# Attend's side rows gathered into a small ring of their own and added by DVE

## The chip, the cores and the metric

One core of a Trainium2 chip runs the whole kernel. The metric is the device time of one execution in microseconds (us), lower is better. TensorE is called PE, VectorE DVE, ScalarE ACT, GpSimd POOL and SyncE SP.

## The reference, cut to what matters

Four graph layers run over 50000 nodes of 128 floats and 50000 edges, sorted by destination. The change touches the second half of the first layer:

```python
h = relu(_ln(x @ W1 + b1, g1, bt1))
ef = concatenate([h[row], h[col]], axis=1)
edge_weights = sigmoid(relu(ef @ We1 + be1) @ We2 + be2)[:, 0]
aggr = segment_sum(edge_weights[:, None] * h[row], col, num_segments=n)
gate = sigmoid(concatenate([h, aggr], axis=-1) @ Wg + bg)
h_new = gate * aggr + (1.0 - gate) * h
return _ln(h_new, g2, bt2)
```

An edge's `ef @ We1 + be1` is the sum of a row that belongs to its source and a row that belongs to its destination, so both are made once for each node, and an edge only needs the sum of two gathered rows.

## The kernel before, in words

The kernel is a row of phases with a barrier of all engines between them: setup, route, enter, attend, weigh, sage, close, relate. Enter writes two tables to HBM: `node0`, 256 floats a node (h, and h times the upper half of We1 plus be1), and `nodeq`, 128 floats a node (h times the lower half of We1). Attend reads them.

Edges come in 392 tiles of 128 (the end is padding), four tiles to a group ("quad"): `EG` = 98 groups, `Q` = 4. Everything runs from the last nodes to the first, and the destinations are denser at low numbers, so the last node blocks need the most edge groups. In attend the engines do this:

- POOL (`Scored.gathers`, line 988) gathers 128 rows of 1 KB for each tile from `node0` into a ring of 64 tiles, that is 16 groups (`QUADS`, line 972). Before group k goes into a place that was used, POOL waits until PE has consumed what lay there (`half_done` against a value from the table `gate`, line 995). Two groups behind (`BEHIND`), `add_side` (line 1009) waits for those rows and gathers `nodeq`'s rows of 512 B by destination with `compute_op=ALU.add` on to the second half of the same rows. Once the adds of group k have landed, POOL increments `rows_done` (line 1021; the last one line 1007).
- DVE (`score_quad`, line 1029) waits for `rows_done` and for ACT's work on the group before, then makes one score a row for each of the four tiles: relu, times We2, summed (line 1038, four instructions). It scores the groups that the next slice needs and then makes the slice's picks (line 865, two instructions).
- ACT (`scale_quad`, line 1042) makes the sigmoid (line 1048) and scales the source rows in the ring in place (line 1052).
- PE (`products`, line 1104) works through 98 slices of 8 pairs of edge tile and node tile: for each pair a matmul of picks by ring rows into the sums (line 1116) and one for the degrees (line 1114). Then it handles one block of 512 nodes: lines 1379 and 910, the gate's matmuls (1385, 1386), and transposes (1181, 1400). How many slices and groups come before each block is read from tables (`pace`, `quads`), since it depends on the data.
- DVE's part of a block: the mix (lines 1292 and 1294, the first of which waits for PE's transposes of line 1400), statistics (1188, 1191), scale and skip (1304, 1307, 1317), and for every fourth block, twice, a chain of 13 small instructions for the scales (1198 to 1211).

Each engine runs one instruction stream; an order between engines exists only by semaphores. POOL's waits and increments stand in its one stream with the gathers.

Of the kernel before, what the change touches and what calls it, by code (L numbers as in the profile page):

```python
# [19 lines left out]
ALU = mybir.AluOpType  # L20
# [3 lines left out]
P = 128  # L24
D = 128
Q = 4
# [5 lines left out]
EG = -(-E // GROUP)  # L32
# [8 lines left out]
RING = 64  # L41
# [5 lines left out]
class Group:  # L47
# [5 lines left out]
    def __init__(self, number, slot, turn, parts, reverse=False):  # L53
        self.n, self.slot, self.turn, self.parts = number, slot, turn, parts
        self.half = slot % 2
        self.row = ((NG - 1) * GROUP + number * -GROUP) if reverse else number * GROUP
# [744 lines left out]
class Merge:  # L801
# [22 lines left out]
    def gathers(self, pl):  # L824

        last = N // P
        for u in range(last + 1):
            t = last - u
            if u >= RING and u % 8 == 0:
                over = max(t - 7, 0) + RING  # L830
                gate = pl.value_load(self.c["gate"][0:1, over:over + 1], min_val=2, max_val=2 * SLICES)  # L831
                pl.wait_ge(self.half_done, gate)
                pl.sem_inc(self.passed, 1)  # L833
            pl.indirect_dma_start(  # L834
                out=self.ring[:, (t % RING) * D:(t % RING + 1) * D], out_offset=None, in_=self.table[:, :],
                in_offset=bass.IndirectOffsetOnAxis(ap=self.index[:, t:t + 1], axis=0)).then_inc(self.gathered[u % 8], 16)
            if u >= 7:
                pl.wait_ge(self.gathered[(u - 7) % 8], 16 * ((u - 7) // 8 + 1))
                pl.sem_inc(self.rows_done, 1)  # L839
        for u in range(last - 6, last + 1):  # L840
            pl.wait_ge(self.gathered[u % 8], 16 * (u // 8 + 1))
            pl.sem_inc(self.rows_done, 1)  # L842
# [125 lines left out]
class Scored(Merge):  # L968
# [1 line left out]


    QUADS = RING // Q
    BEHIND = 2

    def __init__(self, ph, c, table, side):
        super().__init__(ph, c, table, ring=False)
        self.side_table = side
        self.ring = ph.sb("ring", [P, RING * 2 * D])
        self.z = ph.sb("z", [P, Q, D])
        self.score = ph.sb("score", [P, Q])  # L980
        self.att = ph.sb("att", [P, Q])
        self.degrees = ph.ps("degrees", (P, GROUP))
        self.added = ph.sems("added", 4)
        self.score_done = ph.sem("score_done")
        self.att_done = ph.sem("att_done")
        self.quad_done = ph.sem("quad_done")

    def gathers(self, pl):

        for k in range(EG):  # L990
            g = EG - 1 - k
            if k >= self.QUADS:
                over = Q * (g + self.QUADS)
                gate = pl.value_load(self.c["gate"][0:1, over:over + 1], min_val=2, max_val=2 * SLICES)
                pl.wait_ge(self.half_done, gate)
                pl.sem_inc(self.passed, 1)
            for q in range(Q):
                t = g * Q + q
                pl.indirect_dma_start(  # L999
                    out=self.ring[:, (t % RING) * 2 * D:(t % RING + 1) * 2 * D], out_offset=None, in_=self.table[:, :],  # L1000
                    in_offset=bass.IndirectOffsetOnAxis(ap=self.c["gidx"][:, t:t + 1], axis=0)).then_inc(self.gathered[k % 4], 16)
            if k >= self.BEHIND:
                self.add_side(pl, k - self.BEHIND)
        for k in range(EG - self.BEHIND, EG):
            self.add_side(pl, k)
        pl.wait_ge(self.added[(EG - 1) % 4], 16 * Q * ((EG - 1) // 4 + 1))
        pl.sem_inc(self.rows_done, 1)

    def add_side(self, pl, k):

        pl.wait_ge(self.gathered[k % 4], 16 * Q * (k // 4 + 1))
        pl.sem_inc(self.passed, 1)
        for q in range(Q):
            t = (EG - 1 - k) * Q + q
            pl.indirect_dma_start(  # L1015
                out=self.ring[:, (t % RING) * 2 * D + D:(t % RING + 1) * 2 * D], out_offset=None, in_=self.side_table[:, :],
                in_offset=bass.IndirectOffsetOnAxis(ap=self.c["qidx"][:, t:t + 1], axis=0),
                compute_op=ALU.add).then_inc(self.added[k % 4], 16)
        if k >= 1:
            pl.wait_ge(self.added[(k - 1) % 4], 16 * Q * ((k - 1) // 4 + 1))  # L1020
            pl.sem_inc(self.rows_done, 1)

    def places(self, k):


        g = k * -1 + (EG - 1)
        return (g % self.QUADS) * (Q * 2 * D)

    def score_quad(self, dve, k):

        at = self.places(k)
        if not isinstance(k, int):
            dve.wait_ge(self.score_done, k)
        dve.wait_ge(self.rows_done, k + 1)
        if not isinstance(k, int):
            dve.wait_ge(self.att_done, k)
        for q in range(Q):
            last = dve.scalar_tensor_tensor(self.z[:, q], self.ring[:, bass.ds(at + (q * 2 + 1) * D, D)], 0.0, self.c["We2"][:, :], ALU.max, ALU.mult,
                                            accum_out=self.score[:, q:q + 1])
        last.then_inc(self.score_done, 1)  # L1040

    def scale_quad(self, act, k):

        at = self.places(k)
        if not isinstance(k, int):
            act.wait_ge(self.quad_done, k)
        act.wait_ge(self.score_done, k + 1)
        act.activation(self.att[:, :], self.score[:, :], ACT.Sigmoid, bias=self.c["be2"][:, 0:1]).then_inc(self.att_done, 1)
        act.wait_ge(self.att_done, k + 1)
        for q in range(Q):  # L1050
            rows = self.ring[:, bass.ds(at + q * 2 * D, D)]
            last = act.activation(rows, rows, ACT.Copy, scale=self.att[:, q:q + 1])
        last.then_inc(self.quad_done, 1)
# [889 lines left out]
```

## Time and profile before

| | |
|---|---|
| median of 3 runs | 5579.91 us (5573.49 to 5583.15) |
| the profiled execution's own time | 5586.17 us |
| its span, first to last instruction | 5584.2 us |
| busy, share of the span | PE 79%, DVE 51%, ACT 46%, POOL 53% |
| DMA, mean over the span | 171 GB/s |
| mean granted TensorE clock | 0.885 of full speed |

The profile is one execution. Busy times don't hold waits, branches and the issuing of ordinary DMAs, so an engine can be the last one with a busy share well below 100%; the gathers on POOL, which it issues by making descriptors, do count as busy. In the lines below, the name after `<-` in brackets or behind an idle time is what ended that idle time.

### The profile page before, as it was taken

Reading aid. Unit: us, or ns where it says so; the run is one execution under the profiler, and the core shown is the slowest. Engines: PE = TensorE matmul, PEld = TensorE weight load, DVE = VectorE, ACT = ScalarE, POOL = GpSimd, SP = SyncE. Lnnn points to the kernel's source line nnn. Section 1 sums busy time; section 2 is a strip of 40 time slices with the busy share of each in tenths; the row PEclk is TensorE's granted clock in tenths of the full one; section 3 lists DMA queues with packets and bytes.
Section 4 is the critical chain, followed back from the end, with each engine's and each line's share of the span. In section 5 each row is a group of like instructions: output and inputs, shape, how many; then the busy total and the mean of one; then the engine's idle time right before and its main releaser. Section 6 shows DMA issues by size and latency. Waiting matters only on the chain. (4 is left out here: it accounts for less than half of the span.)

```text
span 5584.2 us, 104588 instructions
## 1 busy us (share of the span) xinstructions
PE 4391.5 (79%) x21706; PEld 3070.5 (55%) x21707; DVE 2870.6 (51%) x10305; ACT 2541.7 (46%) x5981; POOL 2946.7 (53%) x2871
## 2 busy tenths in 40 slices
PE   1999488777777426667599999997889998769997
PEld 1888354444445325556566677774444444436665
DVE  3999267676776357778623333333333333313333
ACT  1999345455555234544333333333666666440000
POOL 3777588756788827346562223464312233507577
PEclk9999788787787558888899999998999999888898
DMA  3777446555555435555454444444878887647664
GB/s 70 268 274 272 122 106 159 139 134 131 138 136 130 89 89 152 152 147 155 123 149 122 121 124 128 134 122 125 291 274 286 287 291 276 219 184 210 192 198 126
DMA packets 1047375, 955.36 MB, mean 171 GB/s; under 512 B 79698, under 2 KB 883590, under 8 KB 1047054
## 3 DMA queue, kind: packets, MB, share of 16 engines
q1 hardware_dynamic: 921294, 771.59, 43.1%
q0 software_dynamic: 125760, 180.64, 14.4%
q14 instruction: 259, 2.12, 0.1%
q8 instruction: 62, 1.02, 0.1%
HBM read 413.83 MB, written 538.11 MB: 170 GB/s over the span
## 5 line engine op out<-in xcount | busy, mean ns | idle before, releaser
L834 POOL DMA_INDIRECT close_ring<-t_mix,const_gidx x391 | 385.8, 987 | 732.4 <-PE close_sums L905 548.7
L834 POOL DMA_INDIRECT norm_ring<-t_h,const_gidx x391 | 385.3, 985 | 632.5 <-PE norm_sums L905 477.4
L1795 PE MATMUL close_pr<-const_Wrel,close_hT 128*128 128x512 f32 x1568 | 706.2, 604 | 0.0
L1015 POOL DMA_INDIRECT attend_ring<-t_nodeq,const_qidx x392 | 625.3, 1595 | 119.4 <-issue 117.6
L834 POOL DMA_INDIRECT weigh_ring<-t_h,const_gidx x391 | 382.0, 977 | 381.8 <-PE weigh_sums L905 167.8
L1765 ACT ACTIVATE close_hr<-close_pr 128x512 f32<-128x512 f32 x784 | 468.3, 597 | 230.0 <-PE close_pr L1795 228.9
L834 POOL DMA_INDIRECT relate_ring<-t_hr,const_ridx x391 | 389.6, 996 | 300.8 <-ACTq L125 137.8
L999 POOL DMA_INDIRECT attend_ring<-t_node,const_gidx x392 | 404.9, 1033 | 248.8 <-issue 110.6
L1795 PEld LDWEIGHTS close_pr<-const_Wrel,close_hT 128*128 128x128 f32 x1568 | 297.1, 195 | 339.6 <-issue 333.5
L1116 PE MATMUL attend_sums<-attend_ring,attend_pick 128*128 x1568 | 433.9, 426 | 0.1
L905 PE MATMUL weigh_sums<-weigh_ring,weigh_pick 128*128 x1568 | 261.9, 335 | 216.6 <-DVE weigh_pick L861 164.0
L1615 ACT ACTIVATE norm_fT<-norm_pf,const_bns 128x512 f32<-128x512 f32 x196 | 152.7, 779 | 487.5 <-PE norm_pf L1628 485.4
L1116 PEld LDWEIGHTS attend_sums<-attend_ring,attend_pick 128*128 128x128 f32 x1568 | 349.9, 275 | 42.8 <-issue 0.4
L905 PEld LDWEIGHTS weigh_sums<-weigh_ring,weigh_pick 128*128 128x128 f32 x1568 | 240.2, 240 | 234.1 <-issue 232.9
L1650 PE MATMUL norm_po<-const_W,norm_fT 128*128 128x256 f32 x1568 | 356.0, 380 | 11.0 <-issue 7.0
L1114 PE MATMUL attend_degrees<-const_one,attend_pick 128*128 128x1 bf16 x784 | 150.7, 192 | 255.0 <-DVE attend_pick L865 249.2
L1650 PEld LDWEIGHTS norm_po<-const_W,norm_fT 128*128 128x128 f32 x1568 | 296.2, 190 | 100.1 <-issue 58.4
L1584 DVE COPY norm_agT<-norm_pT 128x512 f32<-128x512 f32 x98 | 67.8, 692 | 549.0 <-PE norm_pT L1181 545.9
L1751 DVE COPY close_hT<-close_pT 128x512 f32<-128x512 f32 x98 | 67.8, 692 | 514.6 <-PE close_pT L1181 514.6
L905 PE MATMUL close_sums<-close_ring,close_pick 128*128 x1568 | 221.3, 299 | 138.4 <-issue 117.0
L905 PEld LDWEIGHTS close_sums<-close_ring,close_pick 128*128 128x128 f32 x1568 | 202.0, 209 | 208.8 <-issue 208.8
L1217 ACT ACTIVATE weigh_ag<-weigh_sums,const_rdt 128x128 f32<-128x128 f32 x392 | 112.1, 369 | 398.9 <-PE weigh_sums L910 398.8
(251 smaller groups left out, 9927.9 us busy)
## 6 DMA issues: line engine op xcount, KB each, us to landing
t_hr<-close_hr SPq DMA_DIRECT2D x97, 2048.0 KB
t_node<-enter_hp SPq DMA_DIRECT2D x97, 512.0 KB
t_h3T<-close_hT SPq DMA_DIRECT2D x98, 256.0 KB, 5.6
relate_hT<-t_h3T SPq DMA_DIRECT2D x98, 256.0 KB
enter_x<-in_x_dram SPq DMA_DIRECT2D x97, 256.0 KB
t_xb<-enter_xb SPq DMA_DIRECT2D x97, 256.0 KB, 2.4
t_nodeq<-enter_hq SPq DMA_DIRECT2D x97, 256.0 KB
attend_h<-t_node SPq DMA_DIRECT2D x97, 256.0 KB
```

What stands on the lines that cost most here:

```text
L834: pl.indirect_dma_start(out=self.ring[:, (t % RING) * D:(t % RING + 1) * D], out_offset=None, in_=self.table[:, :], in_offset=bass.Indirec ...
L905: last = te.matmul(self.sums[:, bass.ds(out, P)], self.pick[:, k], self.ring[:, bass.ds(row, D)], start=False, stop=False, skip_group_chec ...
L999: pl.indirect_dma_start(out=self.ring[:, (t % RING) * 2 * D:(t % RING + 1) * 2 * D], out_offset=None, in_=self.table[:, :], in_offset=bass ...
L1015: pl.indirect_dma_start(out=self.ring[:, (t % RING) * 2 * D + D:(t % RING + 1) * 2 * D], out_offset=None, in_=self.side_table[:, :], in_of ...
L1114: te.matmul(self.degrees[:, bass.ds(tile, 1)], self.pick[:, k].bitcast(BF16)[:, 1::2], self.c["one"][:, :], start=False, stop=False, skip_ ...
L1116: last = te.matmul(self.sums[:, bass.ds(out, P)], self.pick[:, k], self.ring[:, bass.ds(row * 2, D)], start=False, stop=False, skip_group_ ...
L1217: last = act.activation(out[:, k, q], m.bank(g)[:, q * D:(q + 1) * D], ACT.Copy, scale=c["rdt"][:, bass.ds(g.tile + q, 1)])
L1584: dve.tensor_copy(agT[:, g.slot(2)], pT[:, :]).then_inc(agT_done, 1)
L1615: act.activation(fT[:, g.slot(2), k], pf[:, :], ACT.Relu, bias=c["bns"][:, 2 + k:3 + k], scale=c["bns"][:, k:k + 1]).then_inc(f_done, 1)
L1650: last = te.matmul(po[:, q * 2 * D:(q + 1) * 2 * D], fT[:, g.slot(2), k, q * P:(q + 1) * P], c["W2"][:, k, :], start=k == 0, stop=k == 1)
L1765: act.activation(hr[:, g.slot(4), j // 2, (j % 2) * 4 * D:(j % 2 + 1) * 4 * D], pr[j % 3][:, :], ACT.Copy).then_inc(piece_moved, 1)
L1795: te.matmul(pr[j % 3][:, :], hT[:, g.slot(4), (j // 2) * P:(j // 2 + 1) * P], c["Wrel"][:, (j % 2) * 4:(j % 2 + 1) * 4, :].rearrange("p r ...
```

## The change

The side rows get a ring of their own, `side`, with places for `SIDE` = 4 groups (8 KB a partition). POOL gathers them there without an add, right behind the group's source rows. Before it does so for group k (from the fifth on), it waits on a new semaphore, `side_free`, until DVE has added group k - 4. The signal that group k - 1 is ready is given behind group k's side gathers. `add_side`, `BEHIND` and the four semaphores `added` go. DVE adds ring and side rows of a group into `z` with one instruction of 128 x 512, which increments `side_free`, drains, and scores from `z` in place.

```diff
-    BEHIND = 2
+    SIDE = 4
...
+        self.side = ph.sb("side", [P, self.SIDE * Q * D])
...
-        self.added = ph.sems("added", 4)
+        self.side_free = ph.sem("side_free")
...
-            if k >= self.BEHIND:
-                self.add_side(pl, k - self.BEHIND)
-        for k in range(EG - self.BEHIND, EG):
-            self.add_side(pl, k)
-        pl.wait_ge(self.added[(EG - 1) % 4], 16 * Q * ((EG - 1) // 4 + 1))
+            if k >= self.SIDE:
+                pl.wait_ge(self.side_free, k + 1 - self.SIDE)
+                pl.sem_inc(self.passed, 1)
+            for q in range(Q):
+                t = g * Q + q
+                pl.indirect_dma_start(
+                    out=self.side[:, t % (Q * self.SIDE) * D:(t % (Q * self.SIDE) + 1) * D], out_offset=None, in_=self.side_table[:, :],
+                    in_offset=bass.IndirectOffsetOnAxis(ap=self.c["qidx"][:, t:t + 1], axis=0)).then_inc(self.gathered[k % 4], 16)
+            if k >= 1:
+                pl.wait_ge(self.gathered[(k - 1) % 4], 32 * Q * ((k - 1) // 4 + 1))
+                pl.sem_inc(self.rows_done, 1)
+        pl.wait_ge(self.gathered[(EG - 1) % 4], 32 * Q * ((EG - 1) // 4 + 1))
         pl.sem_inc(self.rows_done, 1)
...
     def places(self, k):
...
-        return (g % self.QUADS) * (Q * 2 * D)
+        return (g % self.QUADS) * (Q * 2 * D), (g % self.SIDE) * (Q * D)
+
+    def rows(self, at, lo):
+        return self.ring[:, bass.ds(at, Q * 2 * D)].rearrange("p (q w) -> p q w", w=2 * D)[:, :, lo:lo + D]
...
+        dve.tensor_tensor(self.z[:, :, :], self.rows(at, D), self.side[:, bass.ds(beside, Q * D)]
+                          .rearrange("p (q w) -> p q w", w=D), ALU.add).then_inc(self.side_free, 1)
+        dve.drain()
         for q in range(Q):
-            last = dve.scalar_tensor_tensor(self.z[:, q], self.ring[:, bass.ds(at + (q * 2 + 1) * D, D)], 0.0, self.c["We2"][:, :], ALU.max, ALU.mult,
+            last = dve.scalar_tensor_tensor(self.z[:, q], self.z[:, q], 0.0, self.c["We2"][:, :], ALU.max, ALU.mult,
```

## Rows read from the trace of the kernel before

**Rows 1.** Busy time by window: PE, PEld, DVE, ACT, POOL, then PEclk, DMA share, GB/s
```profile
614.75:1411.70 796.95, 583.60 (x2473) 364.99 (x2471) 508.80 (x2032) 375.43 (x902) 567.01 (x432) 0.79 0.54 128
1411.70:1984.10 572.40, 380.95 (x1635) 254.23 (x1633) 333.01 (x1414) 256.25 (x661) 463.20 (x352) 0.72 0.53 121
```
**Rows 2.** The page's costliest groups: busy us, mean ns of one, idle before
```profile
L1015 POOL DMA_INDIRECT attend_ring<-t_nodeq,const_qidx x392 | 625.3, 1595 | 119.4 <-issue 117.6
...
L834 POOL DMA_INDIRECT weigh_ring<-t_h,const_gidx x391 | 382.0, 977 | 381.8 <-PE weigh_sums L905 167.8
...
L999 POOL DMA_INDIRECT attend_ring<-t_node,const_gidx x392 | 404.9, 1033 | 248.8 <-issue 110.6
```
**Rows 3.** POOL in order of time: start, duration, instruction, idle before it
```profile
614.75 1.03 POOL L999 DMA_INDIRECT attend_ring<-t_node,const_gidx  x1 [31.33 <-POOLq L128]
616.08 0.95 POOL L999 DMA_INDIRECT attend_ring<-t_node,const_gidx  x1 [0.30 <-issue]
...
1411.73 1.00 POOL L999 DMA_INDIRECT attend_ring<-t_node,const_gidx  x1 [22.02 <-PE attend_sums L1116]
...
1901.70 1.53 POOL L1015 DMA_INDIRECT attend_ring<-t_nodeq,const_qidx  x1 [0.30 <-issue]
```
**Rows 4.** Waits from 1100 to 1500, 1500 to 1830, 1830 to 2010: total, times, longest
```profile
PE attend_degrees L1114 <- DVE attend_pick L865: 43.9, 15, 7.0
...
DVE attend_d L1292 <- PE attend_pgt L1400: 27.1, 10, 5.2
...
PE attend_degrees L1114 <- DVE attend_pick L865: 41.2, 16, 7.2
...
DVE attend_d L1292 <- PE attend_pgt L1400: 5.5, 3, 2.6
...
DVE attend_z L1038 <- POOLq L1021: 91.3, 10, 11.7
```
**Rows 5.** DVE in order of time: the first scoring instruction of five groups
```profile
663.98 0.29 DVE L1038 SCALAR_TENSOR_TENSOR attend_z<-attend_ring,const_We 128x128 f32<-128x128 f32 x1 [11.60 <-POOLq L1021]
...
1616.86 0.29 DVE L1038 SCALAR_TENSOR_TENSOR attend_z<-attend_ring,const_We 128x128 f32<-128x128 f32 x1 [0.93 <-issue]
...
1835.23 0.29 DVE L1038 SCALAR_TENSOR_TENSOR attend_z<-attend_ring,const_We 128x128 f32<-128x128 f32 x1 [0.75 <-issue]
...
1905.35 0.29 DVE L1038 SCALAR_TENSOR_TENSOR attend_z<-attend_ring,const_We 128x128 f32<-128x128 f32 x1 [11.68 <-POOLq L1021]
...
1984.13 0.29 DVE L1038 SCALAR_TENSOR_TENSOR attend_z<-attend_ring,const_We 128x128 f32<-128x128 f32 x1 [6.50 <-POOLq L1007]
```
**Rows 6.** DVE in order of time: two 128x512 instructions with a drain between
```profile
1305.10 0.69 DVE L1292 TENSOR_TENSOR attend_d<-attend_pgt,attend_d 128x512 f32<-128x512 f32 x1 [0.34 <-issue]
1305.90 0.69 DVE L1294 TENSOR_TENSOR attend_d<-attend_d,attend_h 128x512 f32<-128x512 f32 x1
```
**Rows 7.** DVE and PE in order of time: first and last of the walk
```profile
782.92 0.69 DVE L1292 TENSOR_TENSOR attend_d<-attend_pgt,attend_d 128x512 f32<-128x512 f32 x1 [4.61 <-PE attend_pgt L1400]
...
1620.71 0.18 PE L1114 MATMUL attend_degrees<-const_one,attend_pick 128*128 128x1 bf16 x1 [3.67 <-DVE attend_pick L865]
```
**Rows 8.** Instructions on tile z up to 1616.5: duration min/median/max, first and last start
```profile
L1038 DVE SCALAR_TENSOR_TENSOR attend_z<-attend_ring,const_We x236: 277/288/344, 639.6 to 1603.6; 128x128 f32<-128x128 f32 x118
```
**Rows 9.** DVE and POOL in order of time at 833 us
```profile
833.49 0.69 DVE L1294 TENSOR_TENSOR attend_d<-attend_d,attend_h 128x512 f32<-128x512 f32 x1
833.63 1.37 POOL L999 DMA_INDIRECT attend_ring<-t_node,const_gidx  x1 [0.30 <-issue]
```
**Rows 10.** DVE in order of time: three groups' scores and one slice's picks
```profile
1302.13 0.29 DVE L1038 SCALAR_TENSOR_TENSOR attend_z<-attend_ring,const_We 128x128 f32<-128x128 f32 x1 [4.65 <-issue]
...
1315.96 0.29 DVE L1038 SCALAR_TENSOR_TENSOR attend_z<-attend_ring,const_We 128x128 f32<-128x128 f32 x1 [0.92 <-issue]
...
1317.30 1.29 DVE L865 TENSOR_TENSOR attend_pick<-const_iota,const_near 128x512 f32<-128x512 f32 x2 [0.38 <-issue]
...
1326.08 0.30 DVE L1038 SCALAR_TENSOR_TENSOR attend_z<-attend_ring,const_We 128x128 f32<-128x128 f32 x1 [1.20 <-issue]
```

More of the change, by code:

```diff
@@ L1001, in gathers @@
                     in_offset=bass.IndirectOffsetOnAxis(ap=self.c["gidx"][:, t:t + 1], axis=0)).then_inc(self.gathered[k % 4], 16)
-            if k >= self.BEHIND:
-                self.add_side(pl, k - self.BEHIND)
-        for k in range(EG - self.BEHIND, EG):
-            self.add_side(pl, k)
-        pl.wait_ge(self.added[(EG - 1) % 4], 16 * Q * ((EG - 1) // 4 + 1))
-        pl.sem_inc(self.rows_done, 1)
[L1009 to L1021, printed above, removed]
+            if k >= self.SIDE:
[10 more added lines that the diff above has]
+        pl.wait_ge(self.gathered[(EG - 1) % 4], 32 * Q * ((EG - 1) // 4 + 1))
+        pl.sem_inc(self.rows_done, 1)
     def places(self, k):
         g = k * -1 + (EG - 1)
-        return (g % self.QUADS) * (Q * 2 * D)
+        return (g % self.QUADS) * (Q * 2 * D), (g % self.SIDE) * (Q * D)
+    def rows(self, at, lo):
+        return self.ring[:, bass.ds(at, Q * 2 * D)].rearrange("p (q w) -> p q w", w=2 * D)[:, :, lo:lo + D]
     def score_quad(self, dve, k):
-        at = self.places(k)
+        at, beside = self.places(k)
         if not isinstance(k, int):
@@ L1042, in scale_quad @@
     def scale_quad(self, act, k):
-        at = self.places(k)
+        at, _ = self.places(k)
         if not isinstance(k, int):
```

## The prediction

> **What bounds the kernel now.** The page gives no single bound: PE is busy 79% of the span, DVE, POOL and ACT about half, and the page's chain lies in the last layer only. The diff touches the attend layer alone, which is fenced off by barriers, so its own stretch has to be read. I first took the busy time by window: from POOL's first gather at 614.75 to the last group's score at 1984.13 POOL is busy 567 + 463 us and issues nearly without a break [rows 1]. Then the costs of its two gathers: 1033 ns for a source gather, 1595 ns for a side gather that adds [rows 2], and 0.30 us between any two [rows 3]. So a group of four tiles costs POOL 4 x 1.33 + 4 x 1.90 = 12.9 us, and 98 groups cost 1266 us of the 1369. POOL looks like the bound.
>
> The waits by stretch tell that it is so only at both ends. From 1100 to 1500 us PE waited 44 us for DVE's picks and DVE 27 us for PE's transposes; from 1500 to 1830 us PE waited 41 us for DVE and DVE 5.5 us for PE; from 1830 us on DVE waited 91 us for POOL [rows 4]. So the layer has three parts. (1) The first three groups: POOL. (2) From there to the 85th group's score at 1835.2 (counted, four scoring instructions a group): DVE and PE in turn, with POOL up to a ring ahead. POOL stops for the ring of 16 groups there, the last time before 1411.73, for 22 us [rows 3]; behind it the 16-group lead is used up slowly, since the groups now come as fast as POOL makes them. (3) The last 13 groups, 1835.2 to 1984.13: POOL [rows 5].
>
> **The change part by part.**
>
> *POOL, cheaper groups.* The new side gather has no add and 512 B a row. The next layer's gathers have that shape and cost 977 ns [rows 2]; I take 0.985. A group then costs 4 x 1.33 + 4 x 1.285 = 10.48 us, against 12.9. The bounds: low, every gather at the 0.95 + 0.30 us of POOL's first ones [rows 3], 10.0 us; high, all eight at 1.33 plus the 0.4 us of stretch told below, 11.07 us.
>
> *Start.* The score of group 1 needs no second and third source group ahead of it any more, and slice 0 waits for three groups. These were scored at 663.98 [rows 5]; now they are landed at 614.75 + 3 x 10.1 + 2.1 = 647.1. The 2.1 is the time from the end of a group's last side gather (1901.70 + 1.53) to its score at 1905.35 [rows 3, 5]. Gain 17 us. Lower bound 12, if PE's and DVE's own start-up takes part of it back; upper 21.
>
> *DVE, one more instruction a group.* A 128x512 add of two SBUF operands is in the trace: lines 1292 and 1294 take 0.69 us each, and with the drain between them the second starts 0.80 us after the first [rows 6]. I take 0.80 us for each of 98 groups, 78 us of DVE's time. Queued behind it on DVE are the group's own score, then the slice's picks, for which PE waits. Where POOL is last it costs nothing but once at the end. In part 2 it counts where DVE is last. I walked back in the order of time through the waits over 1.4 us, of PE for picks and of DVE for PE's transposes: between the wait of DVE that ends at 782.92 and PE's that ends at 1620.71 [rows 7] there are twelve stretches that begin with such a wait of DVE and end with one of PE, and in which DVE is therefore last; the longest is the final one, 130 us. 33 of the 55 groups scored between 690 and 1618 us lie in them, so 33 x 0.8 = 26 us is the least if the rest hides in DVE's waits, and 55 x 0.8 = 44 us the most. Some new stretches will turn DVE's, so I take 30.
>
> So the 60th group is scored 30 - 17 = 13 us later than now. It is the 60th: 236 scoring instructions, four a group, end before it, and its own begins at 1616.86 [rows 5, 8].
>
> *The new wait.* This is what I think decides. The side rows have four places instead of sixteen, so POOL's queue waits at the side gather of group k until DVE has added group k - 4, and behind that wait stand the signal that group k - 1 is ready and all later source gathers. POOL can be three groups ahead of DVE, not some 14. In the middle it costs nothing: DVE takes one group in 10 to 16 us, more than 10.48. But the lead with which POOL went into the dense end is gone. From the 60th score on 38 groups follow; from then POOL runs without a pause, one group in 10.48 us, and still comes last: the 64th group's side gather starts when the 60th is added, 1616.86 + 13 + 0.8 = 1630.7; it lands after 4 x 1.285 + 2.1 = 7.2 us at 1637.9; 34 groups more take 356.3; the last lands at 1994.2, its scoring proper starts after the add at 1995.0. Now it is 1984.13: **+11 us**. The same sum from other groups gives less (the 85th, landed by this sum at about 1858, is also about DVE's own time for it, 1835.2 + 13 + up to 20), so the two limits lie close together and the answer depends on 0.3 us a group.
>
> *Edits at nothing.* The four `added` semaphores and the waits on them give way to larger counts on `gathered`; DMA time falls (the add's own reading of the ring goes), but no engine waits for bandwidth here, with DMA engines half busy [rows 1]. ACT and PE are unchanged: ACT reads the score, PE the source half of the ring. What comes after the last score is unchanged.
>
> *A rule against this change.* Some of POOL's gathers are longer than the rest: the one at 833.63 took 1.37 us where 0.95 is usual, beside the two-input add of line 1294 at 833.49 [rows 3, 9]. So a DVE add can stretch a gather by 0.4 us. On average it does little: the source gathers' mean of 1.03 is 0.08 above those 0.95, which makes 0.6 us for a group's eight, under some 5 us of such DVE work a group (my estimate from the adds, scores and picks of [rows 6, 8, 10]); a further 0.69 us would make 0.09 us a group, or 3 us over 34. The Trainium skill, page "SBUF — State Buffer", section "SBUF: two separate sides", says that DVE and GpSimd share one port pair as an exclusive lock held for the whole instruction, though with two SBUF inputs only against GpSimd operations that read SBUF. If that lock stopped descriptor making for each add, the rival below named lock would hold; the row shows part of such a stop.
>
> **The sum.** The profiled execution is 5586.17 us with a span of 5584.2; the median of the runs shown is 5579.91. The +11 is a difference within the span, so I put it on the median: 5591 us.
>
> **The rivals.**
> - *Hidden add, faster:* the adds fall into DVE's waits and gathers run at 10.0 us a group. For it: PE's waits and DVE's alternate; against: 5.5 us of DVE waits for PE after 1500. The 60th score is 17 us earlier: 1599.9 + 0.8 + 7.1 + 340 + 0.8 = 1948.6, that is -35: 5545 us.
> - *DVE last everywhere, slower:* the add counts at all 55 groups and POOL's group costs 11.07: 1616.86 + 27 + 0.8 + 7.4 + 376.4 + 0.8 = 2029.3, +45: 5625 us. It decides once DVE's step, 13.8 us with its scale instructions and 10.1 without [rows 10], has no pause left in either kind; PE's 44 us of waits speak for it, DVE's 27 against.
> - *Lock:* every add stops a gather for its 0.69 us: 34 x 0.69 = 23 on the likeliest: 5614 us.
> - *The small ring doesn't bind:* the change then does what a full lead would allow. The 85th score comes at 1835.2 + 33, and 13 groups follow at about 4 us each on DVE (0.8 of add, 1.34 to the next work, half of a slice's 1.29 of picks [rows 10], and gaps): 1920, -64: 5516 us. The wait in the diff speaks against it.
>
> **How the numbers follow.** Likeliest case 0.50, from 5573 to 5609 (the start's and the adds' bounds, and 10.2 to 10.8 us a group); hidden add 0.20; DVE last 0.20; lock 0.06; ring not binding 0.04. A measurement of this kernel can tell about 0.2%, 11 us, from no change. Of the likeliest case some 0.07 lies under that, 0.27 within and 0.16 above; the hidden add gives 0.17 faster and 0.03 same. Together 0.28 faster, 0.30 same, 0.42 slower. The range 5552 to 5619 leaves out the far half of the hidden and the slow case and the last one.
>
> **What would show it.** Right: side gathers near 1.0 us; the third score near 648; the 60th near 1630; POOL's waits for the ring of 16 gone, waits for DVE's add in their place before some 1630 and none after; POOL issuing without a break, 10.5 us a group, until about 1990. Wrong: the last groups' scores less than 9 us apart (the ring doesn't bind, or POOL isn't last), side gathers of 1.5 us (the add was not their price), or a 60th score before 1610 or after 1650 (the add's share of the path).

## The result, and the profile after

The changed kernel is **faster**, by 0.9%: 5528.78 us (median of 4 runs, 5526.49 to 5543.1) against 5581.04 us (4 runs on the same chip, 5573.49 to 5583.15), a ratio of 0.9914 with a 95% interval of 0.9895 to 0.9934. The forecast was 5591, with a range that began at 5552. The profiled execution took 5530.96 us with a span of 5528.9, so 55.3 us have gone from the span.

Where they went is read first. Each phase begins with POOL's first gather, so a tile's line with the times of its first and last instruction marks the phases. The first two lines are of the kernel before, the other two of the changed one: source gathers by ring, duration min/median/max in ns, first and last start in us.

```profile
L834 POOL DMA_INDIRECT weigh_ring<-t_h,const_gidx x391: 938/945/1580, 2081.0 to 2744.8; - x196
L834 POOL DMA_INDIRECT norm_ring<-t_h,const_gidx x391: 938/944/1423, 2790.3 to 3762.3; - x196
```
```profile
L834 POOL DMA_INDIRECT weigh_ring<-t_h,const_gidx x391: 939/947/1582, 2061.2 to 2699.1; - x196
L834 POOL DMA_INDIRECT norm_ring<-t_h,const_gidx x391: 939/947/1465, 2739.5 to 3710.9; - x196
```

Attend begins at 614.8 before and 615.2 after. So it lasts 1466 us before and 1446 after, 20 us less. The layer behind it, weigh, in which not one line of the program differs, lasts 709 us before and 678 after, 31 us less. The rest (sage, whose tiles are called norm, then close and relate to the end) is 4 us shorter. **The larger part of the gain lies in a phase that the diff doesn't touch.**

Attend itself, in the views of the prediction. Busy time by window, to answer [rows 1]:

```profile
614.75:1411.70 796.95, 592.89 (x2530) 371.99 (x2528) 550.49 (x2137) 385.18 (x923) 400.53 (x390) 0.80 0.44 125
1411.70:1965.00 553.30, 366.45 (x1577) 246.94 (x1577) 350.95 (x1406) 247.67 (x641) 400.74 (x395) 0.71 0.45 130
```

POOL is busy 401 + 401 us, where it was 567 + 463, and DVE 42 us more in the first window. The page's two gathers, to answer [rows 2]: busy us, mean ns, idle before them.

```profile
L1008 POOL DMA_INDIRECT attend_side<-t_nodeq,const_qidx x392 | 399.8, 1020 | 427.3 <-DVE attend_z L1034 319.7
...
L1000 POOL DMA_INDIRECT attend_ring<-t_node,const_gidx x392 | 401.5, 1024 | 151.9 <-issue 107.9
```

A side gather costs 1020 ns where it cost 1595. POOL's new waits, for DVE's add, hold 320 us. POOL in order of time: the last two of those waits, then the first side gather of the 65th group and that of the 98th:

```profile
1588.67 1.04 POOL L1008 DMA_INDIRECT attend_side<-t_nodeq,const_qidx  x1 [7.71 <-DVE attend_z L1034]
...
1602.92 1.03 POOL L1008 DMA_INDIRECT attend_side<-t_nodeq,const_qidx  x1 [3.72 <-DVE attend_z L1034]
...
1613.27 0.95 POOL L1008 DMA_INDIRECT attend_side<-t_nodeq,const_qidx  x1 [0.30 <-issue]
...
1958.26 0.94 POOL L1008 DMA_INDIRECT attend_side<-t_nodeq,const_qidx  x1 [0.30 <-issue]
```

The wait that ends at 1602.92 is the last: it ends 1.5 us after the 60th group's add. Behind it POOL goes without a pause: 33 groups from 1613.27 to 1958.26, 10.45 us each. DVE in order of time: the adds of the 3rd group, of three groups near 1290, and of the 60th and the 98th; they answer [rows 5, 10].

```profile
647.33 0.69 DVE L1034 TENSOR_TENSOR attend_z<-attend_ring,attend_side 128x512 f32 x1 [8.34 <-POOLq L1013]
...
1281.88 0.69 DVE L1034 TENSOR_TENSOR attend_z<-attend_ring,attend_side 128x512 f32 x1 [4.30 <-issue]
1296.14 0.69 DVE L1034 TENSOR_TENSOR attend_z<-attend_ring,attend_side 128x512 f32 x1 [1.04 <-issue]
1297.96 1.29 DVE L865 TENSOR_TENSOR attend_pick<-const_iota,const_near 128x512 f32<-128x512 f32 x2
1306.44 0.69 DVE L1034 TENSOR_TENSOR attend_z<-attend_ring,attend_side 128x512 f32 x1 [0.93 <-issue]
...
1601.42 0.69 DVE L1034 TENSOR_TENSOR attend_z<-attend_ring,attend_side 128x512 f32 x1 [1.03 <-issue]
1965.10 0.69 DVE L1034 TENSOR_TENSOR attend_z<-attend_ring,attend_side 128x512 f32 x1 [8.23 <-POOLq L1015]
```

| group | before [rows 5] | forecast | after |
|---|---|---|---|
| 3rd | 663.98 | 647.1 | 647.33 |
| 60th | 1616.86 | 1629.9 | 1601.42 |
| last | 1984.13 | 1994.2 | 1965.10 |
| from 60th to last | 367.3 | 364.3 | 363.7 |

The start and the end of the layer are as forecast to within a microsecond. The middle isn't: the 60th group comes 15 us earlier, not 13 later. Two questions follow: why weigh is shorter, and why 98 adds cost so little.

### The profile page after: what moved, and what is told of

It is laid out like the page before. It is cut to its first block and busy times, and to the rows that moved or that the text cites. A ratio compares the mean times of both kernels' runs of the same rounds, so it can differ in the third digit from the quotient of the medians.

```text
span 5528.9 us, 104489 instructions
## 1 busy us (share of the span) xinstructions
PE 4378.1 (79%) x21706; PEld 3063.7 (55%) x21707; DVE 2929.0 (53%) x10403; ACT 2542.5 (46%) x5981; POOL 2720.1 (49%) x2871
## 3 DMA queue, kind: packets, MB, share of 16 engines
q8 instruction: 62, 1.02, 0.1%
## 5 line engine op out<-in xcount | busy, mean ns | idle before, releaser
L1008 POOL DMA_INDIRECT attend_side<-t_nodeq,const_qidx x392 | 399.8, 1020 | 427.3 <-DVE attend_z L1034 319.7
L1000 POOL DMA_INDIRECT attend_ring<-t_node,const_gidx x392 | 401.5, 1024 | 151.9 <-issue 107.9
```

The lines of the kernel that those rows point to most:

```text
L1000: pl.indirect_dma_start(out=self.ring[:, (t % RING) * 2 * D:(t % RING + 1) * 2 * D], out_offset=None, in_=self.table[:, :], in_offset=bass ...
L1008: pl.indirect_dma_start(out=self.side[:, t % (Q * self.SIDE) * D:(t % (Q * self.SIDE) + 1) * D], out_offset=None, in_=self.side_table[:, : ...
```

## Experiments on the layer that wasn't changed

**Theory.** Counted in the built programs, the changed kernel has 6599 DVE instructions against 6640. Each of the 44 copies of `score_quad` in it computes fewer moving addresses: the four score instructions read from `z`, whose place is fixed. So all DVE code behind attend lies 41 instructions further forward, and with it weigh's loop: 333 instructions and the branch back, one turn for every 8 blocks, at 4551 to 4884 before and at 4510 to 4843 after. The trace shows what happens where DVE jumps back in that loop. DVE in order of time, weigh's line 853, two turns before and one after:

```profile
2228.47 0.17 DVE L853 COPY weigh_near<-const_near 128x16 f32 x1 [3.50 <-issue]
...
2279.64 0.17 DVE L853 COPY weigh_near<-const_near 128x16 f32 x1 [3.73 <-issue]
```
```profile
2252.86 0.17 DVE L853 COPY weigh_near<-const_near 128x16 f32 x1 [0.57 <-issue]
```

The idle time before the loop's first instruction is 3.05 to 3.9 us in nine turns before, and at most 0.6 after, and no other engine ends it ("issue"). Over weigh's stretch, first the waits (total, times, longest), then the packets of the queue that loads instructions, before and after:

```profile
DVE weigh_near L853 <- issue: 36.4, 30, 3.9
q14 instruction: 66, 0.54, 0.2%
```
```profile
DVE weigh_near L853 <- issue: 10.6, 30, 0.6
q14 instruction: 22, 0.18, 0.1%
```

So 44 packets of 8 KB fewer, and 26 us less idle time. The Trainium skill, page "Runtime: NRT & Kernel Launch", section "Instruction fetch mechanics", says that an engine holds two blocks of 256 instructions, and that a taken branch to a target outside them must load it before execution goes on. By its block size, 4551 to 4884 touches three blocks (17 to 19) and 4510 to 4843 two (17 and 18). The rival: weigh is shorter because attend's end, the state of the DMA queues or PE's clock is different when it starts; then no shift of code matters. Two kernels tell these apart.

**e1: the kernel before, its code moved forward by 60 instructions.** The added drains run once, before weigh's first DVE work; the loop then lies at 4611 to 4944, two blocks (18 and 19).

```diff
             dve.memset(x[:, 0, 2:4, :], 0.0).then_inc(blanked, 1)
+            for _ in range(60):
+                dve.drain()
             until = m.vector_start(dve)
```

> The kernel before, with 60 drains at the start of weigh's DVE stream and nothing else changed. Code placement theory: weigh's DVE loop of 333 instructions goes from three blocks of 256 instructions into two, as in the changed kernel; the nine idle times of 3.1 to 3.9 us ahead of line 853 fall to about 0.6, the instruction queue's packets in weigh fall from 66 to about 22, weigh (first gather to the next layer's first) takes 679 to 686 us instead of 709, the whole 0.9945 to 0.9960 of before; attend stays at 1466 us. Rival (weigh is faster because of what attend leaves behind: memory places, clock, queues): weigh stays at 709, the whole within 0.1%.

Measured: 5544.19 us (5 runs, 5533.95 to 5553.52), ratio 0.9943 with 0.9923 to 0.9963. Weigh lasts 678.1 us, as in the changed kernel. The same two views over weigh's stretch, and one turn of the loop:

```profile
DVE weigh_near L853 <- issue: 12.9, 31, 2.4
q14 instruction: 21, 0.17, 0.1%
...
2268.43 0.17 DVE L853 COPY weigh_near<-const_near 128x16 f32 x1 [0.59 <-issue]
```

The 2.4 us stand once, ahead of the loop (2077.64), right behind the added drains; every turn of the loop is at 0.62 or less.

**e2: the changed kernel with 41 such drains**, which puts the loop back to 4551 to 4884.

> The changed kernel with 41 drains at the start of weigh's DVE stream, so that the code from there on lies where it lay before the change. Code placement theory: weigh takes about 709 us instead of 678, with nine idle times of over 3 us ahead of line 853, attend stays at 1446, the whole about 5560, 0.9960 to 0.9970 of before. Rival: weigh stays at 678 and the whole at 5529, 0.991.

Measured: 5557.83 us (9 runs, 5550.51 to 5577.01), against 5573.6 for the kernel before on that chip; ratio 0.9978 with 0.9964 to 0.9992. That is a little nearer to the kernel before than either theory's number for the whole. Weigh lasts 702.8 us, and its long idle times are back:

```profile
DVE weigh_near L853 <- issue: 39.4, 31, 4.0
q14 instruction: 67, 0.55, 0.2%
...
2260.00 0.18 DVE L853 COPY weigh_near<-const_near 128x16 f32 x1 [4.00 <-issue]
```

What follows: the place of weigh's DVE loop in the program makes 24 to 31 us, and it can be had or taken away in either kernel without touching attend. The rival falls: in e1 attend is the kernel before's, in e2 the changed one's. What the runs show is the place; that the edges of the 256-instruction blocks decide is an inference, which the four places run (4510, 4551, 4611, and 4639 in e4) and the packet counts bear out. With the loop in its old place the change is worth 12 us of the whole (0.9978, 4 to 20 us by its interval), which agrees with its work in attend (1466.2 and 1459.3 us before and in e1, with the same attend code, against 1446.0 and 1447.8 after and in e2: 12 to 20 us). The phases of all runs, in us from first gather to first gather:

| | attend | weigh | sage | close | relate | span | idle "issue" before L853 |
|---|---|---|---|---|---|---|---|
| before | 1466.2 | 709.3 | 1037.5 | 1191.8 | 564.6 | 5584.2 | 36.4, longest 3.9 |
| after | 1446.0 | 678.3 | 1037.6 | 1187.9 | 563.9 | 5528.9 | 10.6, longest 0.6 |
| e1 before, 60 drains | 1459.3 | 678.1 | 1038.3 | 1188.2 | 571.4 | 5551.5 | 12.9, longest 2.4 |
| e2 after, 41 drains | 1447.8 | 702.8 | 1036.2 | 1182.9 | 565.0 | 5549.9 | 39.4, longest 4.0 |
| e3 before, add, fixed | 1460.2 | 673.7 | 1037.8 | 1188.1 | 564.8 | 5541.4 | 10.6, longest 0.6 |
| e4 before, add, moving | 1480.1 | 670.4 | 1036.9 | 1183.0 | 560.5 | 5547.4 | 10.7, longest 0.6 |
| e5 side ring 2 | 1462.9 | 681.6 | 1035.9 | 1182.9 | 568.7 | 5550.9 | 10.6 |
| e6 side ring 5 | 1437.5 | 676.1 | 1037.6 | 1191.3 | 570.9 | 5530.2 | 10.6 |
| e7 side ring 7 | 1426.5 | 677.4 | 1037.9 | 1187.6 | 568.5 | 5513.5 | 10.6 |
| e8 before, no add in DMA | 1388.8 | 703.4 | 1036.7 | 1182.9 | 561.2 | 5490.4 | 37.1, longest 4.0 |

e3 to e8 tell the same without having been made for it: every kernel whose weigh loop turns with at most 0.6 us of idle time has a weigh of 670 to 682 us, and e8, whose DVE code is the kernel before's, idles up to 4.0 and has one of 703. For the readings below, attend's own times are compared, never the whole.

## Experiments on the price of the add

**e3 and e4: the kernel before with one more DVE instruction a group.** POOL, its accumulating gathers and the ring stay. DVE takes the maximum of the ring's second halves (the rows that the gather has already added) with themselves into `z`, as long as the add (0.69 us), and drains. In e3 the scores then read `z` at fixed addresses, as in the changed kernel; in e4 they read the ring at moving addresses, as in the kernel before. One theory: the register work that goes with the moving addresses pays for the add. The other: the add hides in DVE's waits whatever the addresses are.

```diff
+        side = self.ring[:, bass.ds(at, Q * 2 * D)].rearrange("p (q w) -> p q w", w=2 * D)[:, :, D:2 * D]
+        dve.tensor_tensor(self.z[:, :, :], side, side, ALU.max)
+        dve.drain()
         for q in range(Q):
-            last = dve.scalar_tensor_tensor(self.z[:, q], self.ring[:, bass.ds(at + (q * 2 + 1) * D, D)], ...
+            last = dve.scalar_tensor_tensor(self.z[:, q], self.z[:, q], ...
```

(e4 has the three added lines alone.)

> The kernel before (ring of 16 groups, gather that adds) with DVE's new instruction alone: a 128x512 maximum of the rows with themselves into z, a drain, and scores from z at fixed addresses; 41 DVE instructions fewer in all, as in the changed kernel. Theory A (the add costs 0.80 us but register work for four moving addresses goes, and what is left hides behind the add): the 60th group's scoring comes 0 to 8 us later than 1616.9, attend takes 1466 to 1472 us, and weigh takes 678. My prediction's rule (0.8 us for each group on the path, 33 to 55 groups): the 60th 26 to 44 us later. Theory B (the adds hide in waits anyhow): the 60th 0 to 3 us later.

> The kernel before with the same 128x512 maximum into z and its drain ahead of each group's scores, but the scores still read the ring at moving addresses, so that no register instruction goes and two come (88 DVE instructions more than before). Theory A: the 60th group's scoring starts 20 to 40 us later than before and later than in the run with fixed addresses by as much. Theory B: 0 to 5 us later, like that run. Weigh's DVE loop lies in two blocks here too, so weigh takes about 678 us in both theories.

Measured: e3 5543.39 us, e4 5549.35, one run each. The 60th group's first instruction in e1 (the kernel before's attend), e3 and e4:

```profile
1612.85 0.29 DVE L1038 SCALAR_TENSOR_TENSOR attend_z<-attend_ring,const_We 128x128 f32<-128x128 f32 x1 [0.92 <-issue]
```
```profile
1614.32 0.69 DVE L1038 TENSOR_TENSOR attend_z<-attend_ring 128x512 f32 x1 [0.95 <-POOLq L1021]
```
```profile
1634.28 0.69 DVE L1038 TENSOR_TENSOR attend_z<-attend_ring 128x512 f32 x1 [0.92 <-issue]
```

With fixed addresses 60 added instructions make 1.5 us; with moving ones 21. e4's program is 129 DVE instructions longer than e3's, so the place of attend's own loop is a rival here too. It falls: both loops have seven turns with an idle time of 4 us or more ahead of the group's first instruction, and over attend these idle times come to the same, e3 first:

```profile
DVE attend_z L1038 <- issue: 86.8, 68, 4.5
DVE attend_z L1038 <- issue: 85.5, 70, 4.4
```

The reason stands between the add and the picks that follow it. e3, then e4:

```profile
1312.56 0.69 DVE L1038 TENSOR_TENSOR attend_z<-attend_ring 128x512 f32 x1 [0.94 <-issue]
1314.36 1.29 DVE L865 TENSOR_TENSOR attend_pick<-const_iota,const_near 128x512 f32<-128x512 f32 x2
```
```profile
1323.53 0.69 DVE L1038 TENSOR_TENSOR attend_z<-attend_ring 128x512 f32 x1 [0.91 <-issue]
1325.63 1.29 DVE L865 TENSOR_TENSOR attend_pick<-const_iota,const_near 128x512 f32<-128x512 f32 x2 [0.39 <-issue]
```

1.80 us against 2.10, and in e4 there is an idle time of 0.39 before the picks that no other engine ends. e3 and e4 differ in the scores' addresses alone, so it belongs to these. The kernel before has it too, 0.38 us [rows 10]. Summed over attend, before and after:

```profile
DVE attend_pick L865 <- issue: 44.6, 89, 1.6
```
```profile
DVE attend_pick L865 <- issue: 13.4, 24, 1.5
```

That is 31 us of DVE time that the change gives back; other idle times of this kind in attend grew, so that all of them together fell by 27. What it leaves of the add's 0.80 us: from a group's first instruction to the picks 1.82 us after (1296.14 to 1297.96) and 1.34 before [rows 10], so 0.48; and whole steps of 14.26 and 10.30 us (1281.88, 1296.14, 1306.44) against 13.83 and 10.12, so 0.2 to 0.4 a group. At 33 to 55 groups this would still be 7 to 22 us. Measured are 1.5 (e3 against e1). e4 against e1, with every group 0.8 longer, gave 21 us, which is 27 groups, below the least of my walk.

For the changed kernel the number is less sure. Counted in each profile from POOL's first gather, the 60th group comes at 1002.1 us in the kernel before, at 996.6 in e1 (the same attend code), and at 983.9 to 986.8 in the four executions of the changed attend (after, e2, e5, e6). The 3rd group comes 17 us earlier, and of these 17 us 16 are left at the 60th against the kernel before and 10 against e1. So all that the change costs in the middle is 1 to 7 us. How it divides between the adds and what else could take back a part of the start isn't shown; against e3, which has the adds too, 11 of the 17 are left. Most of what the fixed addresses left of the add hid in waits, then, as e3, a single run, shows alone.

## Experiments on the small ring

**e5, e6, e7: the changed kernel with a side ring of 2, 5 and 7 groups.** e5 and e6 change one number (`SIDE = 2`, `SIDE = 5`). For e7 the room had to be made: `z` and three small tiles lie in place of constants that only the enter phase reads.

```diff
-    SIDE = 4
+    SIDE = 7
...
-        self.z = ph.sb("z", [P, Q, D])
+        self.z = q4(c["spare"][:, 0:Q * D])
...
-        ve, half, root = (ph.sb(n, [P, 4 * Q]) for n in ("ve", "half", "root"))
+        ve, half, root = (
+            c["spare"][:, 4 * D + k * 4 * Q:4 * D + (k + 1) * 4 * Q] for k in range(3))
...
+        spare = ph.sb("spare", [P, 6 * D])
+        for k, n in enumerate(("W1", "b1", "be1", "bt2")):
+            c[n] = spare[:, k * D:(k + 1) * D]
```

If the ring sets the end as the prediction says, a place more in it moves the last group by one POOL group. In numbers: the side gathers of group 60 + `SIDE` start 1.5 us after the 60th add, take 5.15, land 2.1 later, and 38 - `SIDE` groups of 10.45 follow.

> The changed kernel with two places for side rows in place of four (weigh's code lies as in the changed kernel). Ring theory (POOL's side gather of group k starts when group k - SIDE is added, and from the 60th add on each group costs 10.45 us): the last group's add starts at 1986 or later where four places gave 1965, and attend takes 1467 us or more (1446 with four), the waits of POOL for DVE's add grow in the middle too. Rival (the small ring doesn't bind; POOL's rate since the start does): the last add within 3 us of 1965.

> The changed kernel with five places for side rows; the DVE program has the same length. Ring theory: one group's time less, the last add at 1955, attend 1436 us (1446 with four). Rival (ring doesn't bind): no change, 1965.

> The changed kernel with seven places for side rows, for which z and three small work tiles lie in the place of enter's weights. Ring theory: three groups' time less, the last add at 1934, attend 1415 us (1446 with four), weigh 678, the whole about 5498, some 0.986 of before. If DVE gets last before the third group's worth is gained, the last add between 1934 and 1955. Rival: 1965 and 5529.

Measured: e5 5552.91 and e6 5532.13 us, one run each; e7 5501.88 (4 runs, 5495.55 to 5515.53), ratio to the kernel before 0.9865 with 0.9834 to 0.9897. The last group's add in each:

```profile
1985.62 0.69 DVE L1034 TENSOR_TENSOR attend_z<-attend_ring,attend_side 128x512 f32 x1 [8.37 <-POOLq L1015]
```
```profile
1957.06 0.69 DVE L1034 TENSOR_TENSOR attend_z<-attend_ring,attend_side 128x512 f32 x1 [8.50 <-POOLq L1015]
```
```profile
1943.63 0.69 DVE L1034 TENSOR_TENSOR const_spare<-attend_ring,attend_side 128x512 f32 x1 [8.38 <-POOLq L1015]
```

| side ring | 60th add | last add | by the sum from its own 60th |
|---|---|---|---|
| 2 | 1602.8 | 1985.6 | 1987.8 |
| 4 | 1601.4 | 1965.1 | 1965.5 |
| 5 | 1602.3 | 1957.1 | 1955.9 |
| 7 | 1609.8 | 1943.6 | 1942.5 |

The sum holds to 2.2 us in all four, and in each DVE waits over 8 us for POOL before the last add. So the small ring binds in the dense end. From the 60th add to the last it takes 382.8, 363.7, 354.8 and 333.8 us with 2, 4, 5 and 7 places, so a place is worth 9 to 10.5 us. In the middle it costs nothing even with two places: the 60th add comes no later. e5's attend was expected to take 1467 us or more and took 1462.9; its last add came as expected. e7's last add was expected at 1934 and came at 1943.6, since its 60th add comes 8.4 us later than in the changed kernel. Most of that gathers between the 5th and the 21st group, and I don't know why; the other four executions of the changed attend lie within 3 us of each other at the 60th, so it is more than their spread.

**e8: the kernel before with plain side gathers.** One change: `compute_op=ALU.add` goes from line 1015, so POOL has its cheap gather with the old ring of 16, and DVE has no add. The kernel leaves the source's part out of the scores; the work of each engine is otherwise the same.

> The kernel before with its side gather's add left out (the destination's row overwrites the source's second half, so the scores leave out the source's part) and nothing put on DVE; ring of 16 groups, two behind. What cheap gathers alone would give: side gathers 1.0 us, POOL 10.5 us a group, waits of POOL for the ring of 16 instead of any of DVE for POOL from the sixth group on; the 60th group within 5 us of 1612 to 1617, the last groups at DVE's own pace of 4 to 5 us, the last score at 1885 to 1905, attend 1370 to 1390 us; weigh 709 (its code lies as before). If the last groups still come 10 us apart, POOL's rate is the bound even with a full lead, and the last score is at 1940 or later.

Measured: 5492.4 us, one run; attend 1388.8 us. The page's line of the side gather, the largest of POOL's waits in attend, and the last group's score:

```profile
L1015 POOL DMA_INDIRECT attend_ring<-t_nodeq,const_qidx x392 | 399.6, 1019 | 119.5 <-issue 118.9
...
POOL attend_ring L999 <- PE attend_sums L1115: 258.9, 40, 27.8
...
1907.91 0.29 DVE L1037 SCALAR_TENSOR_TENSOR attend_z<-attend_ring,const_We 128x128 f32<-128x128 f32 x1 [4.22 <-POOLq L1007]
```

With nothing changed but the accumulate, a side gather falls from 1595 to 1019 ns, so it was the accumulate that cost, not the row's size or the place it is put. The last group comes 76 us earlier than before: that is what cheaper gathers give with a full lead. It was expected by 1905, with groups 4 to 5 us apart at the end; the last seven steps are 6.7 us each on the mean. The changed kernel gets 19 us of the 76 in the last score and e7 40.5. At the 60th group e8 is no further than the changed kernel (990.8 us from the first gather against 986.2); from there to the last it takes 299.7 us where the changed kernel takes 363.7. There the small ring costs up to 64 us: POOL can't carry a lead into the dense end. With a full lead DVE would come last in part of it, and the adds would count there; no run has both, so how much of the 64 a larger ring could give isn't shown beyond e7's 30.

## Why the prediction was wrong

Point by point, by its own steps.

- *POOL is the bound at both ends, DVE and PE between*: right. POOL's last wait for DVE is at 1602.92; from then on it doesn't pause.
- *A POOL group of 10.48 us*: measured 10.45 in the dense end, where source gathers take 1013 ns and side gathers 989 (taken: 1033 and 985). Right, as was its reason (e8).
- *The start, 17 us*: 16.7. Right.
- *The new wait, and from the 60th group to the last 364.3 us*: 363.7. Right; the ring binds as described (e5, e6, e7). The rival of a ring that doesn't bind is out: e8 gives what it would bring.
- *The adds, 30 us on the path, 26 at least*: **failed**. Measured 1.5 (e3 against e1), and 1 to 7 for all that the middle of the changed kernel costs. Two things were wrong. The unit: 0.80 us is the add with its drain, but the same edit takes the moving addresses from four score instructions, and I costed only what it adds. The 0.38 us of idle time before the picks was in [rows 10] and I read past it. It leaves 0.2 to 0.48 us a group. And the count: a walk over waits of 1.4 us and more marked 33 of 55 groups as DVE's. e4, at the full unit, came to 27 groups; e3, with the smaller unit, to fewer than eight. That the stretches of the walk had room in waits too short for it would explain this, but no run shows it group by group.
- *"What comes after the last score is unchanged"*: **failed**, and it is the larger error: -31 us in weigh. It holds for the work, but not for the code: instructions that a phase has less move the loops of all later ones. There was no term for it. It could have been counted ahead: the idle times of 3 us and more before line 853, once a loop turn, are in the trace of before.
- *No lock*: over attend the source gathers' mean is 1024 ns and the side gathers' 1020 with the 98 adds, and 1015 and 1019 in e8, which has none. So with the adds a gather is longer by some 10 ns at most. The Trainium skill, page "SBUF — State Buffer", section "SBUF: two separate sides", has a lock held for a whole instruction, with two SBUF inputs only against GpSimd operations that read SBUF; no such stop shows in these means. That a single gather can be stretched by an add, as the prediction read from one row, was not isolated.

The sum, mended with the first failure alone: +11 us less the 28.5 by which the adds were too dear is -17.5 us, 5562 on the median (5568 if the middle costs 7). That is the *hidden add* rival with its POOL rate replaced by the likeliest; it lies inside the range. The 31 us of weigh bring it to 5531 (5537), against 5528.78 measured. The remaining 4 us of the span (close) have no cause shown; close takes 1183 to 1192 us in the other runs.

## What to carry to other kernels

Cost an edit of a hot instruction by everything its engine issues for it, the register work of moving addresses included; idle time with no releaser right behind such instructions is its price in the trace. If an edit changes the length of an engine's program, look at each later loop for an idle time that returns with every turn and is released by nobody, and check whether the shift takes it away or brings it; a few drains ahead of the loop tell in one run. A ring that replaces a deeper one costs nothing in the middle, where its producer waits anyway, and in the stretch where the producer comes last about one of its steps for every place that it lacks, up to the number at which another engine comes last.

## What the runs showed of the hardware that I had not expected

- A DVE loop of 333 instructions idles 3.05 to 4.0 us at a turn at one place of the program, and 0.6 us when it lies 41 instructions lower or 60 or 88 higher, with 21 or 22 packets of instruction loading over the phase in place of 66 or 67. It makes 24 to 31 us in a phase of 700. The Trainium skill, page "Runtime: NRT & Kernel Launch", section "Instruction fetch mechanics", calls the crossing of a block boundary mostly hidden. In straight code no run here speaks against that, but at a loop's turn it was not hidden.
- Attend's own DVE loop, 603 instructions before and 595 after, is longer than two such blocks, and idles 4.0 to 4.9 us at a turn before and 4.1 to 4.3 after. That a shorter loop would take this away was not tried.
- Addresses computed at run time for four DVE instructions a group made 20 us over 60 groups (e4 against e3). The idle time behind each such set of four is about 0.4 us.
- An indirect gather of 128 rows of 512 B keeps POOL 1.60 us with an accumulate and 1.02 us without, with 0.30 us behind either.
